# MoE routing of all 2,048 tokens in one pass, placed in numbered slots of the shared expert

## What was changed

The routing is done once for all 16 tiles. The step of the router at which each piece runs is fixed by number (30 slots: slots 0 to 10 follow the chunks of group 0, 11 to 14 its down tiles, 15 to 25 and 26 to 29 those of group 1). Norms and transposes of tiles 4 to 15 lie in slots 3 to 13, the logits of all tiles in slot 14, and choice, weights and placing in slots 14 to 18, each on operands of 128 columns instead of 32. The tables lie in slot 21, the one-hot pairs that build the token lists in 19 to 27, where TensorE consumes a pair one slot after VectorE begins it, and the final pick of the lists in slots 28 and 29. Running counts over the tiles come from prefix sums on VectorE and one accumulating matmul. Statistics and norms of the first four tiles move into the last loop of the attention. On GpSimd's queue the clearing of the gather buffers also waits for the logits. SyncE stores the first piece of the last expert's row one tile earlier.

```diff
@@ -57,6 +57,17 @@
...
+STAT_AT = {k: (6 + k,) for k in range(10)}
+ROOT_AT = {1: 1, 5: 2, 9: 3}
+XM_AT = {3: (4, 5), 4: (6, 7), 7: (8, 9), 8: (10, 11), 11: (12, 13), 12: (14, 15)}
+K_LOGITS, K_SOFT, K_FIRST, K_SECOND, K_WEIGHT, K_PLACE, K_TAB, K_PICK = 14, 14, 15, 16, 17, 18, 21, 28
+PAIR_AT = {19: range(0, 4), 20: range(4, 8), 23: range(8, 12), 24: range(12, 16),
+           25: range(16, 20), 26: range(20, 26), 27: range(26, 32)}
+NSLOT = 2 * (IC + 4)
...
@@ -287,7 +300,7 @@
                 e.wait_ge(S[f"ld_s{q}"], 16)
                 store_weights(R_SHARED, q, "st_s")
             for m in range(M1):
-                for q in {M0: (0, 1, 2), M0 + 1: (3,)}.get(m, ()):
+                for q in {M0 - 1: (0,), M0: (1, 2), M0 + 1: (3,)}.get(m, ()):
...
@@ -400,6 +413,7 @@
             for q in range(NP):
                 cast_in(0, R_FIRST, q, f"ld_e{q}")
             e.wait_ge(S["t_u"], IC)
+            e.wait_ge(S["t_lg"], 1)
             for i in range(3):
...
+            def xm_transpose(tau):
...
+            def logits():
+                e.wait_ge(S["v_xe"], TT)
+                for tau in range(TT):
+                    for k in range(HC):
+                        o = k * 512 + tau % 4 * 128
+                        r = e.matmul(pth[:, tau * E:(tau + 1) * E], xmfm[tau // 4][:, o:o + 128],
+                                     wrt[:, k * E:(k + 1) * E], start=(k == 0), stop=(k == HC - 1))
+                r.then_inc(S["t_lg"], 1)
+            def ranks():
+                e.wait_ge(S["v_oh"], 1)
+                e.matmul(pth[:, 128:256], trib[:], pre[1][:, 64:192], start=True, stop=False)
+                e.matmul(pth[:, 128:256], onesb[:], pre[0][:, 56:184], start=False, stop=True)
+                e.matmul(pth[:, 256:264], onesb[:], pre[0][:, 184:192], start=True, stop=True).then_inc(
+                    S["t_rk"], 1)
+            def pair(n):
+                e.wait_ge(S["v_pos"], 1)
+                e.wait_ge(S["v_ohc"], n + 1)
+                e.matmul(pth[:, 0:128], ohr[n % 4][:], ohc[n % 4], start=(n == 0),
+                         stop=(n == 2 * TT - 1)).then_inc(S["t_lst"], 1)
+            def pick():
+                e.wait_ge(S["v_lst"], 1)
+                e.matmul(pth[:, 0:NJ], lst[:], sel[:], start=True, stop=True).then_inc(S["t_sel"], 1)
+            def router():
+                for k in range(NSLOT):
+                    for tau in XM_AT.get(k - 1, ()):
+                        xm_transpose(tau)
+                    if k == K_LOGITS:
+                        logits()
+                    if k == K_WEIGHT:
+                        ranks()
+                    for n in PAIR_AT.get(k - 1, ()):
+                        pair(n)
+                    if k == K_PICK + 1:
+                        pick()
                     yield
 
             def shared(g, n0, m0, b, ld, slots):
...
-            for _ in router(0, 1):
-                pass
-            slots = router(1, NSP)
+            for tau in range(4):
+                xm_transpose(tau)
+            slots = router()
+            e.wait_ge(S["v_xe"], 4)
             shared(0, 0, 0, 1, lambda q: e.wait_ge(S[f"ld_s{q}"], 16), slots)
...
+            def root3(sp):
...
+            def norm3(tau):
+                e.wait_ge(S["v_aff3"], tau // 4 + 1)
+                if tau >= XR:
+                    e.wait_ge(S[f"st_xm{tau % XR}"], 16 * (tau // XR))
+                    e.wait_ge(S["t_xt"], tau - XR + 1)
+                e.activation(xm[tau % XR][:], x2[:, tau * H:(tau + 1) * H], AF.Identity,
+                             bias=stat["a3"][:, tau:tau + 1],
+                             scale=stat["r3"][:, tau:tau + 1]).then_inc(S["s_xm"], 1)
+                e.wait_ge(S["s_xm"], tau + 1)
+                e.dma_start(out=xm_tp[:, tau, :], in_=xm[tau % XR][:]).then_inc(
+                    S[f"st_xm{tau % XR}"], 16)
+            def router():
+                for k in range(NSLOT):
+                    if k - 1 in ROOT_AT:
+                        root3(ROOT_AT[k - 1])
+                    for tau in XM_AT.get(k, ()):
+                        norm3(tau)
+                    if k == K_SOFT + 1:
+                        e.wait_ge(S["v_lgm"], 1)
+                        e.activation(rt[:, 0:128], rt[:, 0:128], AF.Exp).then_inc(S["s_rexp"], 1)
+                    yield
             weights(NSP - 1)
+            root3(0)
             sqrt(stat["r2"][:, TT - 4:TT])
             for tau in range(TT - 4, TT):
                 norm2(tau)
+            e.wait_ge(S["t_sc"], NSP * NQ)
+            for tau in range(4):
+                norm3(tau)
...
+            def stats3(tau):
+                ln_stats(x2_halves(tau), "m3", "v3", tau)
...
@@ -1112,8 +1161,11 @@
                 take_band(g)
                 if g + 1 < TT:
                     spread(g + 1)
+                stats3(g - (TT - 4))
                 stats2(g)
+            variance3(0)
             variance("2", TT - 4, TT)
+            affine3(0)
             affine("2", TT - 4, TT, 2 + NSP)
...
+            def soft():
...
+            def first():
...
+            def second():
+                e.scalar_tensor_tensor(rt[:, 128:256], oh[0][:], -2.0, rt[:, 0:128],
                                        op0=A.mult, op1=A.add)
                 e.drain()
-                best(rt[:, 96:128], 1, sp)
-                e.tensor_tensor(mb[:], oh[0][:, sp * 32:(sp + 1) * 32],
-                                oh[1][:, sp * 32:(sp + 1) * 32], op=A.add).then_inc(S["v_oh"], 1)
-                ws = rt[:, 180:184]
-                e.tensor_tensor(ws, rt[:, 160:164], rt[:, 164:168], op=A.add)
+                best(rt[:, 128:256], 1)
+                e.tensor_tensor(tb[:, 0:128], oh[0][:], oh[1][:], op=A.add)
+                e.tensor_tensor(pre[1][:, 64:192], oh[0][:], oh[1][:], op=A.add)
+                e.drain()
+                e.tensor_copy(pre[0][:, 64:72], tb[:, 0:8])
+                e.tensor_tensor(pre[0][:, 72:192], tb[:, 8:128], tb[:, 0:120], op=A.add)
+                e.drain()
+                e.tensor_copy(tb[:, 128:144], pre[0][:, 64:80])
+                e.tensor_tensor(tb[:, 144:256], pre[0][:, 80:192], pre[0][:, 64:176], op=A.add)
+                e.drain()
+                e.tensor_copy(tb[:, 0:32], tb[:, 128:160])
+                e.tensor_tensor(tb[:, 32:128], tb[:, 160:256], tb[:, 128:224], op=A.add)
+                e.drain()
+                e.tensor_copy(pre[0][:, 64:128], tb[:, 0:64])
+                e.tensor_tensor(pre[0][:, 128:192], tb[:, 64:128], tb[:, 0:64], op=A.add).then_inc(
+                    S["v_oh"], 1)
+                e.drain()
...
+            def place():
...
+                e.wait_ge(S["t_rk"], 1)
+                e.tensor_copy(cnt[:], pth[:, 256:264])
+                e.tensor_tensor(rk3, pth[:, 128:256].rearrange("p (a b) -> p a b", b=E),
+                                cv(C_BASE, E).unsqueeze(1).to_broadcast([128, TT, E]),
+                                op=A.add).then_inc(S["v_pos"], 1)
                 e.drain()
                 for k in range(2):
-                    pf, col, row = [t[k][:, sp * 4:sp * 4 + 4] for t in (posf, colf, rowf)]
...
+            def router():
+                for k in range(NSLOT):
+                    if k - 1 in ROOT_AT:
+                        affine3(ROOT_AT[k - 1])
+                    for tau in STAT_AT.get(k, ()):
+                        stats3(tau)
+                    if k in ROOT_AT:
+                        variance3(ROOT_AT[k])
+                    for tau in XM_AT.get(k - 1, ()):
+                        take_xt(tau)
+                    if k == K_SOFT:
+                        soft()
+                    if k == K_FIRST:
+                        first()
+                    if k == K_SECOND:
+                        second()
+                    if k == K_WEIGHT:
+                        shares()
+                    if k == K_PLACE:
+                        place()
+                    if k == K_TAB:
+                        e.wait_ge(S["ld_iota"], 16)
+                        tables()
+                    for n in PAIR_AT.get(k, ()):
                         pair(n)
-                        if n % 4 == 3:
-                            yield
-                    pick()
+                    if k == K_PICK:
+                        pick()
                     yield
...
-            stats3(0)
-            for _ in router(0, 1):
-                pass
-            slots = router(1, NSP)
+            stats3(4)
+            take_xt(0)
+            take_xt(1)
+            stats3(5)
+            take_xt(2)
+            take_xt(3)
+            slots = router()
```

More of the change, by code:

```diff
@@ L198, in build_program @@
         colf = [en(nc.sbuf_tensor(f"colf{k}", [128, TT], F32)) for k in range(2)]
-        ohc = [en(nc.sbuf_tensor(f"ohc{i}", [128, 128], F16)) for i in range(4)]
+        ohca = en(nc.sbuf_tensor("ohca", [128, 512], F16))
+        ohc = [ohca[:, i * 128:(i + 1) * 128] for i in range(4)]
```

(153 more changed lines are left out.)

## What the kernel has to compute

```python
x = x + _layernorm(attn(_layernorm(x), w1, w2, v))       # 16-wide additive window attention, H = 1024
x = x + _layernorm(moe(_layernorm(x), ...))

def moe(x, w_router, wg, wu, wd, wg_s, wu_s, wd_s):      # E = 8 experts, I = 1408
    scores = softmax(xf @ w_router.T)
    topk_w, topk_idx = top_k(scores, 2)
    topk_w = topk_w / (topk_w.sum(-1, keepdims=True) + 1e-20)
    cw = (one_hot(topk_idx, E) * topk_w[..., None]).sum(1)
    eo = einsum(silu(xf @ wg[e]) * (xf @ wu[e]), wd[e])  # for each expert e
    y = einsum('te,teh->th', cw, eo)
    return y + silu(xf @ wg_s) * (xf @ wu_s) @ wd_s      # the shared expert
```

## Baseline

| | before |
|---|---|
| time, median of 3 | 1567.75 us (1567.55 to 1568.23) |
| the profiled execution's own time | 1579.92 us |
| its span (slowest core) | 1578.2 us |
| PE, DVE, ACT, POOL busy | 76%, 42%, 33%, 16% |
| DMA queue q0 (GpSimd's) | 60.4% of 16 engines' span |

### Its profile

One profiled execution on the slowest core, in us unless ns is written; L12 is line 12 of the kernel. 1 busy time (PEld: TensorE's weight loads), 2 busy tenths in 40 slices (PEclk: granted clock), 3 DMA queues, 4 the chain that ended last, 5 costly groups with the idle time before them and its releaser, 6 DMA issues.

```text
span 1578.2 us, 19243 instructions; the slowest of 8 cores (1547.0 to 1578.2 us)
## 1 busy us (share of the span) xinstructions
PE 1199.2 (76%) x6410; PEld 554.9 (35%) x6410; DVE 664.0 (42%) x1382; ACT 524.2 (33%) x562; POOL 247.6 (16%) x274
## 2 busy tenths in 40 slices
PE   0577888697642037867879999999999999678855
PEld 0232333232111013423435555555555555333322
DVE  4147587777855305553112222222222222115667
ACT  1147879778832023310111111111111121113122
POOL 4000000000000000000223333333333332112220
PEclk9799899898965567989989999999999999888988
DMA  9999999999999999799871272726713911968763
GB/s 243 146 108 109 105 113 109 121 118 120 118 119 121 123 176 243 266 167 169 183 254 43 65 269 65 248 92 230 265 55 132 403 56 38 302 246 291 254 227 133
DMA packets 59214, 262.05 MB, mean 166 GB/s; under 512 B 24782, under 2 KB 25166, under 8 KB 50640
## 3 DMA queue, kind: packets, MB, share of 16 engines
q0 software_dynamic: 38288, 176.72, 60.4%
q1 hardware_dynamic: 18528, 79.92, 13.7%
q10 hardware_dynamic: 2304, 4.20, 0.7%
HBM read 541.45 MB, written 114.82 MB: 416 GB/s over the span
## 4 chain that ended last, share of the span: by engine, by line
PE 57%; DVE 11%; DMA 9%; ACT 8%; issue 6%; another core or an unknown queue 5%; DVEq 4%; ACTq 0%; POOL 0%; SPq 0%; POOLq 0%
PE po L724 11%; PE pg L694 11%; PE pu L700 11%; DMA wbuf<-wb,idxw 4%; ACT arg L803 4%; PE psc L501 4%; PE po L663 4%; PE pq L474 3%; PE pg L645 3%; PE pq L485 2%; DMA wrtb<-wrt 2%; PE pu L652 2%; DVE arg L982 2%; PE pB L532 1%
## 5 line engine op out<-in xcount | busy, mean ns | idle before, releaser
L803 ACT ACTIVATE arg<-arg 128x2048 bf16<-128x2048 bf16 x128 | 237.6, 1900 | 47.7 <-DVE arg L982 47.3
L854 ACT ACTIVATE sg<-pg 128x384 bf16<-128x384 f32 (+1 forms) x161 | 91.8, 571 | 420.1 <-PE pg L694 259.6
L694 PE MATMUL pg<-wbuf,xT 128*128 128x512 bf16 (+1 forms) x936 | 207.3, 365 | 26.2 <-DMA wbuf<-wb,idxw 25.0
L387 POOL DMA_INDIRECT wbuf<-wb,idxw x148 | 146.4, 989 | 424.2 <-PE pu L700 226.9
L1369 DVE TENSOR_TENSOR hb<-sg,pu 128x512 bf16<-128x512 bf16 (+1 forms) x117 | 75.2, 643 | 316.8 <-PE pu L700 316.8
L501 PE MATMUL psc<-arg,vspb 128*16 128x512 bf16 x512 | 148.2, 420 | 77.3 <-ACT arg L803 76.9
L700 PE MATMUL pu<-wbuf,xT 128*128 128x512 bf16 (+1 forms) x936 | 204.5, 361 | 0.0
L724 PE MATMUL po<-wbuf,hT 128*128 128x512 bf16 x858 | 193.5, 382 | 7.8 <-DMA wbuf<-wb,idxw 7.8
L982 DVE TENSOR_TENSOR arg<-pjw,qw 128x2048 bf16<-128x2048 bf16 x128 | 154.6, 1223 | 48.0 <-PE psc L501 44.5
L861 ACT ACTIVATE yo<-po 128x512 f32<-128x512 f32 x94 | 55.9, 597 | 257.0 <-PE po L724 215.1
L645 PE MATMUL pg<-xmfm,wbuf 128*128 128x512 bf16 x352 | 89.1, 399 | 58.9 <-DMA wbuf<-wp 58.0
(11 more groups left out here) (177 smaller groups left out, 1079.4 us busy)
## 6 DMA issues: line engine op xcount, KB each, us to landing
wb<-wp POOLq DMA_DIRECT2D x12, 2048.0 KB, 284.0
eo_d<-yo SPq DMA_DIRECT2D x39, 512.0 KB
wb<-wp POOLq DMA_DIRECT2D x6, 2816.0 KB, 336.3
wbuf<-wp POOLq DMA_DIRECT2D x6, 2048.0 KB, 57.3
wb<-wp POOLq DMA_DIRECT2D x6, 1536.0 KB, 309.1
wbuf<-wp POOLq DMA_DIRECT2D x3, 2816.0 KB, 92.7
x<-x SPq DMA_DIRECT2D x4, 2048.0 KB, 23.1
x_d<-x SPq DMA_DIRECT2D x16, 512.0 KB, 131.6
```

Source lines behind the costliest of these rows:

```text
L387: e.indirect_dma_start(out=wbuf[b][:, PBASE[q]:PBASE[q] + PIECE[q]], out_offset=None, in_=d_wb[q][0:n * 128, :], in_offset=bass.IndirectOf ...
L694: r = e.matmul(pg[n % 2][:, 0:w], xT[j % 2][:, k * 128:(k + 1) * 128], wbuf[buf_of(j)][:, o:o + w], start=(k == 0), stop=(k == HC - 1))
L803: e.activation(arg[n % NARG][:], arg[n % NARG][:], AF.Tanh).then_inc(S["s_tanh"], 1)
```

## Forecast, written ahead of the run

It took TensorE's waits in the shared expert's stage (577 to 771 us) as the bound: 20 + 28 - 12, about 36 us, counted as 30 because DMA is full, giving 1538 us, between 1522 and 1556.

## Measured

Slower: a run takes 0.68% more time than it did.

The changed kernel takes 1578.8 us (median of five runs), the kernel before 1567.6 us: a ratio of 1.0068 (95% interval 1.0052 to 1.0084). It is 11 us slower, where 30 us of gain were forecast.

The account below looks back on a forecast made before the run.

Parts of the forecast that it names:

- Group 0's chunks end 20 us earlier, held only by the shared expert's last weights: Shared expert's stage, group 0: its down projection can start near 624 instead of 645 us, 20 us gained.
- Group 1 loses about 28 us of stops: Group 1: pairs' stops (about 25 us) and earlier rounds' stops go, against 3 us of logits and some 8 of VectorE lag.
- The pick behind the last down tile exposes about 12 us of gather: After the shared expert's last down tile: the pick exposes the gather of tokens, about 12 us taken off TensorE's gain.
- The first expert's casts move from 668 to about 636 us, DMA is full, so 30 of 36 us are left: First expert's row of weights: slot 12 brings casts from near 668 to about 636 us; with DMA full, 30 us count.
- The way to a slower kernel: the third block's weights land near 808 us as before: Third block: the earlier stage is lost waiting for weights, and the longer attention tail gives 1570 us; slower 0.07.

## Looking back

### Why the prediction was wrong

It forecast 1538 us from TensorE's waits in the shared expert's stage; the kernel took 1578.8 us, 0.68% more than before. **Main cause:** the change starts the first expert's casts of weights about 22 us earlier in the stage, into the time in which the stores of the shared expert's result tiles had half-free DMA engines before (share 0.52 from 640 to 660 us, now 1.03). There a 512 KB result store lands 47.6 us after its issue, the two result buffers stay taken, and TensorE stands for 37.9 us before the fourth down tile of group 0. Holding these casts until that group's down tiles were done, and nothing else, brought the kernel back to 0.9999 (0.9978 to 1.0019) of the kernel before: all of the loss.

The steps, one by one:

- *Group 0's chunks end 20 us earlier, held only by the shared expert's last weights.* 12.5 us. The right kind of gain, too large: these weights were there 9 us before the down projection began, but TensorE waited some 8 us for normed tiles, whose six buffers waited for their own stores in the same full engines.
- *Group 1 loses about 28 us of stops.* Its chunks took 25.3 us less (50.9 for 76.2 us). Right.
- *The pick behind the last down tile exposes about 12 us of gather.* 13.7 us on the slowest core. Right as a wait, but not as a price: with the pick two slots earlier the kernel still took 1.0062 of the time before, because the wait moved to the pairs and to weights.
- *The first expert's casts move from 668 to about 636 us, DMA is full, so 30 of 36 us are left.* This is the step that failed. The casts did go out at 638 us, but that was luck in part: from the start of the stage they moved by 22 us, not 32, and the stage itself began 7 us earlier in this trace (570.1 for 577.2 us on core 1). Above all the sign was wrong. "DMA is full" took 6 us off, without a sum behind them, and was used only to ask whether the casts keep up with TensorE. In the 20 us into which the casts moved DMA was not full (0.52): that room was the result stores', and an eviction waits for each of these; they were left out of the sum. An earlier start of one transfer was booked as a gain where it pushed out another.
- *The way to a slower kernel: the third block's weights land near 808 us as before.* Not what happened: the third block started at 805 us on core 1, but waited for no weights (10.2 us before); TensorE itself came late.

That the loss is one of transfers and not of the routing schedule was shown by taking bytes out: without the stores of the shared expert's weights (8.65 MB, ahead of the result stores in SyncE's queue) the changed kernel took 0.9883 of the unchanged kernel before, and the kernel before without them 0.9985. The one-round routing is then worth 1.0%, 16 us, and TensorE's 37.9 us wait is nil although the casts start as early: with nothing in front, the first result store landed in 3.0 us, before the casts began. So the full wait needs both, the weights' stores in front in the same queue and the casts beside it (37.9 us; 11.7 with the casts held; none without the stores in front). How they divide it, the store itself shows: 3.0 us with neither, 21.4 behind the weights' stores alone, 47.6 with both. Of the 26 us that the casts add, 12 are added to the last weights' store in front, which landed 47.2 us after its issue, against 34.8 with the casts held, and the rest to the result store itself. Beside the casts, from 660 to 670 us, SyncE's queue got 93 packets through for the casts' 95, but these took 87.0% of the engines' time and its own 8.9%; it moved 0.34 MB where it had moved 3.14 in the 10 us before the casts. The Trainium skill's page "DMA: Bandwidth & Descriptors" ("Queues, rings and completion order") says that each DMA engine takes turns between the queues that have work for it, packet by packet. The counts of 95 and 93 agree with that.

Even 16 us is half of the 30 forecast. With the evictions of group 0's last two tiles waiting for no store, the third block came 14 us earlier, of the 39 that TensorE had won there; most of the rest came back as waits of group 1's down tiles for stores (15.2 and 4.5 us) with the DMA share at 1.01, in part perhaps because that kernel issued four stores in a row. From the start of the stage to the third block the kernels with all their transfers took 221 to 235 us. That the transfers hold them there is argued from this and from the two kernels without the weights' stores; which transfer would have to go for the whole 30 us was not found. The change also moved the clearing of the gather buffers behind the logits and one store of the last expert's weights ahead by a tile; neither was run alone, and whether they cost anything is not shown.

### What to carry to other kernels

Where DMA is full, a stage's gain in compute can't be counted until it is known which transfer then ends last. List every transfer that some engine waits for, stores too: a result buffer is free when its store has landed, so an earlier prefetch can stop the compute engine through the eviction. Before booking "this load now starts 30 us earlier", look at what used the engines in those 30 us.

### What the runs showed of the hardware

The same 512 KB store took 3.0 us to land with nothing in front and no cast beside it, 20.3 us beside the casts alone, 21.4 us behind the last of 8.65 MB of stores in its own queue, and 47.6 us with both. Two queues that shared the engines got about as many packets through (95 and 93 in 10 us), but 1.34 and 0.34 MB, and took 87.0% and 8.9% of the engines' time, so the stores' queue was slowed by the time that the casts' packets took. Taking 8.65 MB of stores out of a stage whose DMA share is near 1 changed one kernel by 0.15% and the other by 1.85% (1.0068 to 0.9883): what these bytes cost depended on whether something waited behind them.
